# Perceiver layer on eight cores: six of 48 ternary pieces moved to part 3, and part 3's turned sums, outputs and projections placed two steps later

## The diff under test

Part 3 gets the last six pieces, one every 8 steps from its first step on. Parts 0 to 2 have 14 pieces each, 12 of them started every 4 steps, 2 at the head of the next part. The column sums of part 3's pieces go to the bank of turned tiles. In part 3, J moves from step 1 to 3 of the next unit, O from 4 to 6 and Z from 5 to 7, except in the last unit, where they stay.

```diff
--- before.py
+++ after.py
@@ -81,7 +81,8 @@
     return ap.bitcast(F32)
 
 
-PART_PIECES = PIECES // (PARTS - 1)
+LAST_PIECES = 6
+PART_PIECES = (PIECES - LAST_PIECES) // (PARTS - 1)
 STEP_PIECES = PART_PIECES - 2
 
 FIRST_SCORES = (0, 8, 1, 9, 2, 3, 4, 5, 6, 7, 10, 11, 12, 13)
@@ -118,8 +119,8 @@
 
 
     ternary_lag = {"Qb": 3, "Qc": 5, "Qd": 6, "Qe": 7, "Qf": 8, "Qg": 11}
-    ternary_begin = {p * STEPS + 13 * j // 4 - 3: p * PART_PIECES + j
-                     for p in range(PARTS - 1) for j in range(STEP_PIECES)}
+    ternary_begin = {p * STEPS + 4 * j - 3: p * PART_PIECES + j for p in range(PARTS - 1) for j in range(STEP_PIECES)}
+    ternary_begin.update({(PARTS - 1) * STEPS + 8 * j: PIECES - LAST_PIECES + j for j in range(LAST_PIECES)})
 
     def ternary(step):
         for what, lag in ternary_lag.items():
@@ -173,7 +174,7 @@
                 order.append(("U", part, u))
             if n + 2 < STEPS:
                 order.append(("H", part, n + 2))
-            if e == (1 if last else 4) and u >= 1:
+            if e == ((1 if u == UNITS - 1 else 3) if last else 4) and u >= 1:
                 order.append(("J", part, u - 1))
             if e == 6 and u + 1 < UNITS:
                 order.append(("A", part, u + 1))
@@ -183,9 +184,9 @@
             if not last:
                 add(part + 1, early.get(n, ""))
             else:
-                if e == 4 and u >= 1:
+                if e == (4 if u == UNITS - 1 else 6) and u >= 1:
                     order.append(("O", part, u - 1))
-                if e == 5 and u >= 1:
+                if e == (5 if u == UNITS - 1 else 7) and u >= 1:
                     add(part, "b12" if u == UNITS - 1 else "")
                     order.append(("Z", part, u - 1))
                 add(part, {STEPS - 5: "c0", STEPS - 1: "n0"}.get(n, ""))
@@ -401,7 +402,7 @@
             return a.rearrange("p (h d) -> p h d", d=HD)
 
         def tsum_bank(i):
-            return ps_turn if i % PART_PIECES >= STEP_PIECES else ps_v
+            return ps_turn if i >= PIECES - LAST_PIECES or i % PART_PIECES >= STEP_PIECES else ps_v
 
         def over_heads(a):
             return a.unsqueeze(2).to_broadcast([P, GROUP, HD])
```

## The program it belongs to

```python
x = x + xattn(layernorm(x), ctx)      # 16 heads, 4 kv heads of 128, 4096 context rows, fp32
x = x + diff_attn(layernorm(x))       # 16 heads
x = x + ffn(layernorm(x))             # weights ternary_quant(w_gate_up), ternary_quant(w_proj)

def ternary_quant(w, g=64):
    w = w.astype(bfloat16)
    scale = clip(mean(abs(w.reshape(-1, g)), -1, keepdims=True), 1e-08, None)
    q = clip(round(w / scale), -1, 1)
    return q * scale
```

## Baseline

| | us |
|---|---|
| median of 3 runs | 901.31 |
| lowest to highest | 900.35 to 902.54 |
| the profiled execution, its own time | 901.38 |
| its span, slowest core | 899.3 |
| spans of the 8 cores | 892.3 to 899.3 |
| TensorE busy | 849.2 (94%) |
| VectorE busy | 617.0 (69%) |
| ScalarE busy | 492.1 (55%) |
| GpSimd busy | 416.4 (46%) |

### Its profile

How to read it: one execution, slowest core, us unless ns; L and a number is a source line. 1 busy time by engine, 2 the same in 40 slices (tenths; PEclk the granted TensorE clock), 3 DMA queues, 4 the chain that set the end, 5 groups by cost and what they waited for, 6 DMA issues and landing times. The chain is left out here.

```text
span 899.3 us, 14754 instructions; the slowest of 8 cores (892.3 to 899.3 us)
## 1 busy us (share of the span) xinstructions
PE 849.2 (94%) x4902; PEld 675.6 (75%) x4926; DVE 617.0 (69%) x1456; ACT 492.1 (55%) x1016; POOL 416.4 (46%) x478
## 2 busy tenths in 40 slices
PE   7989999999999999989999999899999999999897
PEld 6767777777787777777877777778777778777785
DVE  4765688888656788786577888865778777752433
ACT  3454288777342787764427877743365566621411
POOL 2447138885446289874461988843610010010012
PEclk9989999999999999999999999999999999999989
DMA  8615023233110233222012232231112221220720
GB/s 228 217 59 209 15 88 100 91 98 92 63 47 30 77 92 103 77 88 101 24 53 76 77 108 87 65 112 36 42 53 71 71 71 48 70 96 1 233 97 7
DMA packets 42203, 75.83 MB, mean 84 GB/s; under 512 B 4560, under 2 KB 16848, under 8 KB 41104
## 3 DMA queue, kind: packets, MB, share of 16 engines
q1 hardware_dynamic: 42128, 74.89, 26.8%
HBM read 64.26 MB, written 10.62 MB: 83 GB/s over the span
## 5 line engine op out<-in xcount | busy, mean ns | idle before, releaser
L616 PE MATMUL x_ps_s<-x_kT_hi,x_q 128*128 128x512 f32 x512 | 213.5, 421 | 14.6 <-DVE x_max_new L968 12.0
L983 DVE TENSOR_TENSOR x_pT_lo<-x_ps_pT,x_pT_hi 128x512 fp32r<-128x512 f32 x256 | 175.8, 688 | 66.1 <-ACT x_pT_hi L806 64.4
L806 ACT CAST x_pT_hi<-x_ps_pT 128x512 fp32r<-128x512 f32 x256 | 149.2, 584 | 122.0 <-PE x_ps_oT L641 114.5
L629 PE MATMUL x_ps_pT<-all_ident,all_p 128*128 128x128 f32 x1024 | 154.1, 273 | 4.3 <-DVE x_pT_lo L983 4.3
L629 PEld LDWEIGHTS x_ps_pT<-all_ident,all_p 128*128 128x128 f32 x1024 | 126.2, 141 | 40.5 <-DVE x_pT_lo L983 9.8
L791 ACT ACTIVATE all_p<-all_p,x_max_new 128x1024 f32<-128x1024 f32 x128 | 147.4, 1152 | 5.7 <-DVE x_max_new L968 5.7
L616 PEld LDWEIGHTS x_ps_s<-x_kT_hi,x_q 128*128 128x128 f32 x512 | 96.6, 189 | 42.9 <-DVE x_max_new L968 11.0
L641 PE MATMUL x_ps_oT<-x_pT_hi,x_v_hi 128*128 128x512 f32 x256 | 121.7, 476 | 2.3 <-ACT x_oT L812 2.3
L968 DVE CUSTOM_DVE_ANT_0 all_p<-x_ps_s,all_mask,x_max_mid 128x512 f32<-128x512 f32 x128 | 94.6, 743 | 15.8 <-PE x_ps_s L616 15.8
L641 PE MATMUL x_ps_oT<-x_pT_lo,x_v_hi 128*128 128x512 f32 x256 | 101.1, 395 | 0.0
L641 PE MATMUL x_ps_oT<-x_pT_hi,x_v_lo 128*128 128x512 f32 x256 | 100.9, 394 | 0.0
(11 more groups left out here) (224 smaller groups left out, 1735.7 us busy)
## 6 DMA issues: line engine op xcount, KB each, us to landing
x_q<-q_dram SPq DMA_DIRECT2D x30, 512.0 KB, 3.9
all_tw<-in_ffn_w SPq DMA_DIRECT2D x48, 256.0 KB, 2.9
x_c_in<-in_context SPq DMA_DIRECT2D x32, 256.0 KB, 3.3
ternary_dram<-x_tr SPq DMA_DIRECT2D x48, 128.0 KB, 2.9
all_p<-in_Wq SPq DMA_DIRECT2D x4, 1024.0 KB, 13.1
q_dram<-x_q SPq DMA_DIRECT2D x8, 512.0 KB, 3.1
all_mask<-in_mask SPq DMA_DIRECT2D x8, 512.0 KB, 6.2
x_c_in<-in_Wo SPq DMA_DIRECT2D x8, 512.0 KB, 3.6
```

Source lines behind the costliest of these rows:

```text
L616: last = nc.tensor.matmul(ps_s[n % 2][:, :], q[:, unit % 2, a, r * P:(r + 1) * P], b[:, u // QT, c * BANK:(c + 1) * BANK], start=(k == 0), ...
L629: last = nc.tensor.transpose(ps_pT[n % 2][:, r * P:(r + 1) * P], p[:, u % 2, r, e * P:(e + 1) * P], ident[:, :])
L806: nc.scalar.copy(pT_hi[:, n % 2, :], ps_pT[n % 2][:, :]).then_inc(pT_hi_done, 1)
L983: nc.vector.tensor_tensor(pT_lo[:, n % 2, :], ps_pT[n % 2][:, :], f32(pT_hi[:, n % 2, :]), ALU.subtract).then_inc(pT_lo_done, 1)
```

## Measured

The kernel now needs 0.92% less time.

The changed kernel takes 894.35 us (median of 4 runs, 892.87 to 894.53) against 901.47 us for the kernel before beside it: a ratio of 0.9908, 95% interval 0.9887 to 0.9929, 7 to 8 us faster. The forecast was 900.3 us, 897.3 at the lowest. Ratios here count only the fast executions, in which the cores run near full clock, and are not exact quotients of the two medians (here 0.9921).

What follows compares the result with a forecast made beforehand. The prediction took TensorE to bound the kernel. Its terms were 901.3 - 2.0 (waits won back) + 1.4 (part 3's pieces) - 0.4 (later sums, outputs and projections) = 900.3 us, range 897.3 to 903.3 us.

Steps and rivals of the forecast that it cites:

- TensorE bounds the kernel, and the change can act only inside waits: Whole kernel: TensorE's instructions stay the same in number and size, so time changes only inside its waits.
- A fifth of 9 us of waits comes back, 2 us: First three parts: TensorE waits about 3 us in each; fewer pieces and an even pace win back 2 us.
- GpSimd takes its share freely in part 3: Part 3: GpSimd, nearly idle there, takes its passes for the six pieces freely; no separate size given.
- An even pace helps: First three parts: two pieces per unit, with one piece in seven gone, help win back 2 us of waits.
- Six pieces cost part 3 1.4 us, the shift wins 0.4: Part 3: pieces delay VectorE 1.18 us each, one in five reaching TensorE, 1.4 us; later sums, outputs, projections regain 0.4.
- The strongest way to slower: activations always on steps 0 and 4: ScalarE's activations meet exponentials, making casts late: 24 units at 0.15 us, about 903.9 us; slower by over 0.2%: chance 0.22.

Runs made afterwards that it cites:

- The count alone: Changed kernel with its 12 stepped pieces per part started at the old pace of 13/4 steps, six pieces still in part 3; 897.6 us, ratio 0.9947.

## Review

### Why the prediction was wrong

In this section an interval is the time from one unit's output copy (L812) to the next one's: of the seven in a part, 1 to 5 are units like any other, and the sixth and seventh hold work of the next part as well. "Parts 0 to 2" is the time from the first such copy of part 0 to that of part 3.

The main cause of the 7 to 8 us is GpSimd. In the kernel before its four passes over each ternary piece, 4.7 us together (1.16 to 1.20 us each), came every 13/4 steps, with the joins of the outputs (1.04 and 1.32 us) between them, and it fell behind. By these durations, and 0.45 us for its two small sums, a unit of 15.4 to 17.2 us asked GpSimd for some 14 us before and asks for some 12 after (an estimate). VectorE, which runs its instructions in order, then stood at the comparison L993 for GpSimd's first pass L1160: 5.2 us in the hundred microseconds from 300 to 400, and none after the change. TensorE, 94% busy, paid a part of that through late score maxima: in the intervals 1 to 6 of the three parts its listed waits came to 11.4 us on the slowest core before, and to 3.9 after. With two of GpSimd's four passes cut to an eighth of their columns and nothing else changed, 14 stepped pieces per part at the old pace, the kernel took 0.9862 of the time before (0.982 to 0.9905), parts 0 to 2 took 11.6 us less, and VectorE's idle time before that comparison went from 5.3 to 0.1 us. Not all of the 11.6 us need have come by that wait: GpSimd's passes also hold VectorE inside an instruction (the last section), some 3 us of comparisons in the whole kernel before, and how much of that reached TensorE is not shown.

The Trainium skill, "PSUM — Partial Sum Buffer", section "Engine vs sequencer instructions", says that the queues of ScalarE, VectorE and GpSimd are strict first in, first out. For VectorE the trace agrees: in the kernel before it stood 1.60 us at the comparison, up to 329.38 us, though the input of the score maximum behind it was ready from 328.9.

Point by point:

- *TensorE bounds the kernel, and the change can act only inside waits.* Nearly right. The intervals 1 to 5 after the change are 15.67 us with no wait of TensorE listed in them. But a part of what the first three parts gave was TensorE's own work moved on: a column sum costs an estimated 0.24 us (in the kernel with the short GpSimd passes an interval with three sums takes 15.78 us, one with two 15.54; the fifth, with two and a short wait, 15.89), and six of them left for part 3, 1.4 us. It comes back there and is not a gain.
- *A fifth of 9 us of waits comes back, 2 us.* This step failed. Parts 0 to 2 gave 8.6 us: 1.4 us of moved sums and some 7.2 us of waits. Taking a share of the waits by a share of the pieces treats them as spread at random over the load. They had in the main one cause, GpSimd as the slowest member of a ring, and in the intervals 1 to 5 they went altogether once it caught up. The row that names it was printed ahead of the forecast: the idle 5.3 us before L993, 5.2 of them for GpSimd's pass. Only the mean duration in it was used. The 9 us were low too, against the 11.4 us listed in six of the seven intervals: the stretch read, 300 to 400 us, stops early in the sixth, while part 1's steps run to 443 us (the 220, 405 and 590 us given as ends of the first three parts are where the next part's key work begins; their last steps come at 261, 443 and 626). The sixth holds the longest wait of each part, 1.24 to 1.26 us, and with 12 pieces per part at the old pace the three sixth intervals fell from 67.4 to 62.2 us.
- *GpSimd takes its share freely in part 3.* No wait of TensorE in part 3 after the change names GpSimd, but it was the wrong question. What mattered was how little room GpSimd had in parts 0 to 2.
- *An even pace helps.* True, and the two halves need each other. Intervals 1 to 5 of the three parts: 242.5 us before, 241.9 with 12 stepped pieces per part at the old pace, 235.2 with the new pace. But the new pace with all 14 stepped pieces ran into the key and value work and took 1.0138 of the time before. The count alone made 0.9947. Pace for the units and count for the end of a part together make the 8.6 us, partly offset: with both, the three sixth intervals fall to 66.2 us on the slowest core and not to 62.2.
- *Six pieces cost part 3 1.4 us, the shift wins 0.4.* The sum was near, 1.0 us foreseen and 1.5 measured (127.5 to 129.0 us), by two terms that were both too small. Without the shift part 3 takes 131.8 us, so the pieces cost 4.3 us and the shift wins 2.8. The largest part of it without the shift was no delay of VectorE's other work: the pieces' sums share a bank with the turned outputs, and TensorE waited 4.1 us for its release. With the shift, the remaining 1.5 us are about the six sums themselves (1.4 us by the estimate above).
- *The strongest way to slower: activations always on steps 0 and 4.* It did not come. Moving all pieces by two steps took the units from 15.67 to 15.52 us, so the old place costs 0.15 us per unit, the size that had been put on the collision, but against waits that vanished it did not make the kernel slower. That ScalarE's collision is what costs it is not shown: the same move also ended the hold by GpSimd that had stretched VectorE's small subtraction of the maxima (L979) from 0.15 to 1.03 us in each unit. Net of the later end of the pieces the move won nothing (538.7 against 538.2 us in parts 0 to 2).

Not settled: why the sixth interval is 21.1 us on some cores and 22.1 on others after the change; the first load of the next part's context landed late on one that took 22.1 (ScalarE waited 2.4 us for it, against 0.8 on one with 21.1), but no run varied it.

### What to carry to other kernels

When the busiest engine waits a little everywhere, follow each wait back past the engine that the view names: list what that engine itself waits for, and look for a helper engine that falls behind. The waits of this ring did not shrink in proportion to the load, they vanished in the units when the slowest member caught up; give it room in pace and in count together, and keep its last item clear of the next phase. Asking for its result later was no remedy here, as another engine waits for the buffer that it frees: with the comparison one step later the kernel took 1.0252 of the time before.

### What the runs showed of the hardware

GpSimd's two-input pass over 128x512 bf16 took 1.16 to 1.20 us where VectorE's comparison of the same shape took 0.415 us unhindered, 2.8 to 2.9 times as long. The Trainium skill, "GPSIMD Engine Reference", section 4.1 "Engine selection", puts two-input operations at about twice VectorE's time; here the measured ratio decides.

On 64 columns GpSimd's pass took 0.304 to 0.338 us, so of the 1.17 us for 512 columns about 0.2 us is there whatever the width (0.304 less an eighth of 512 columns at (1.17 - 0.304) / 448 us each).

VectorE's comparison has a mean of 498 ns from 300 to 400 us in the kernel before, and 415 to 417 ns after the change and with the short GpSimd passes. The mean hides two kinds. On the slowest core of the kernel before 42 of the 48 comparisons took 0.41 to 0.43 us, and the six others, 0.92 to 0.99 us, all began while GpSimd's pass at L1144 ran and ended 0.28 us behind it. VectorE's subtraction of the score maxima on 128x4 (L978 before, L979 after) takes 0.15 us, but after the change 18 of 32 took 0.43 to 1.04 us, and each of these ended 0.02 us behind a pass of GpSimd that had begun first:

```profile
341.94 1.04 POOL L1144 TENSOR_TENSOR all_o<-all_o,x_alpha 128x512 f32<-128x512 f32 x1
342.34 0.92 DVE L993 TENSOR_TENSOR x_tkeep<-x_tabs,x_tdelta 128x512 bf16<-128x512 bf16 x1
```

```profile
325.20 1.16 POOL L1174 TENSOR_TENSOR x_tr<-x_tdelta,x_tkeep 128x512 bf16<-128x512 bf16 x1
325.35 1.03 DVE L979 TENSOR_TENSOR x_diff<-x_max_new,x_max_old 128x4 f32<-128x4 f32 x1
```

The first pair is of the kernel before, the second of the kernel after. So a pass of GpSimd can hold a VectorE instruction until it ends, and the profile then shows no wait but a longer instruction. After the change fifteen of the eighteen held subtractions stand in the intervals 1 to 5 of the first three parts, in which no wait of TensorE is listed.
